# A gathered recommender kernel: two tiles of 128, three of 64 and two of 32 rows in place of 32, 128, 128, 128, 64, 32

## The diff under test

The list of tiles is new. Steps of a small tile's first product are run inside products two to six of the tile before it (`ASIDE`: 9 of 13 for the first tile of 64, 7 for each of the next two, 11 for the first tile of 32, 8 for the last), in the bank `first_acc`, with the two feature buffers taken in turn. In all tiles but the last the biases are now given to the rectifying activations, so that these handle one chunk of features each; in the last tile the first bias of each layer is still added by matmuls, and the second by VectorE to the features before the residual. `REDUCED` says how many bags of the next tile VectorE sums within each layer.

```diff
@@ -24,16 +24,17 @@
 REST = P // QUADS
 QUAD = QCHUNKS * P + REST
 
-TILES = [32, 128, 128, 128, 64, 32]
+TILES = [128, 128, 64, 64, 64, 32, 32]
 LAST = len(TILES) - 1
 FIRST_ROW = [sum(TILES[:t]) for t in range(len(TILES))]
 
 
 
-ASIDE = {}
-
-
-REDUCED = {(32, 128): [0, 1, 1, 0], (128, 128): [0, 2, 2, 1], (128, 64): [1, 4, 4, 1], (64, 32): [1, 5, 4, 1]}
+ASIDE = {(128, 64): [1, 2, 2, 2, 2], (64, 64): [1, 1, 2, 1, 2], (64, 32): [1, 3, 3, 2, 2], (32, 32): [1, 2, 2, 2, 1]}
+
+
+REDUCED = {(128, 128): [0, 2, 2, 1], (128, 64): [1, 4, 4, 1], (64, 64): [1, 3, 3, 1], (64, 32): [1, 6, 4, 1],
+           (32, 32): [1, 4, 3, 1]}
 REDUCED_IN = [REDUCED[pair] for pair in zip(TILES, TILES[1:])] + [[0] * 4]
 REDUCED_BEFORE = [0] + [sum(r) for r in REDUCED_IN[:-1]]
 
@@ -269,7 +270,7 @@
 LIN_W = sum(HC) + 3 * FC
 PARAMS = LIN_W + FC
 
-BIAS_ROWS = 2 * LAYERS * QUADS
+BIAS_ROWS = LAYERS * QUADS
 
 
 def of_block(ap, tile, block):
@@ -297,7 +298,7 @@
         by_batch = sb("by_batch", [P, QUADS * QUAD])
         consts = sb("consts", [P, CONSTS])
         params = sb("params", [P, PARAMS])
-        biases = sb("biases", [BIAS_ROWS, QUAD])
+        biases = sb("biases", [BIAS_ROWS, max(HIDDENS) // QUADS])
         lin_b = sb("lin_b", [1, 1])
         y = sb("y", [1, P])
         slots = [sb(f"slot{i}", [P, max(HIDDENS)]) for i in range(SLOTS)]
@@ -355,6 +356,7 @@
         unit_turned = sem("unit_turned")
         unit_added = sem("unit_added")
         unit_ready = sem("unit_ready")
+        residual_ready = sem("residual_ready")
         lin_done = sem("lin_done")
         y_ready = sem("y_ready")
         stored = sem("stored")
@@ -424,6 +426,7 @@
                 dve.wait_ge(unit_turned, u + 1)
                 nc.vector.tensor_tensor(features, turned_ap, features, ALU.add).then_inc(unit_added, 1)
 
+            dve.wait_ge(small_in, 64)
             for tile in ALL:
                 t, m, feat = tile.t, tile.m, feat_of(tile)
                 for k in range(REDUCED_BEFORE[t], FC):
@@ -433,6 +436,12 @@
                     for _ in range(REDUCED_IN[t][n]):
                         add_rows(t + 1, done)
                         done += 1
+                    if n < LAYERS and tile.last:
+
+                        dve.wait_ge(bank_done, banks_before(t, 2 * n + 1))
+                        bias = params[:, B2[n]:B2[n] + FC].unsqueeze(2).to_broadcast([P, FC, m])
+                        nc.vector.tensor_tensor(feat, feat, bias, ALU.add).then_inc(residual_ready, 1)
+                        dve.wait_ge(residual_ready, n + 1)
                     if n < LAYERS:
                         u = units_before(t, 2 * n + 1)
                         for b in tile.f_blocks():
@@ -464,29 +473,30 @@
                 b, u = tile.h_blocks(n)[s], units_before(tile.t, 2 * n) + s
 
                 act.wait_ge(unit_turned, u + 1)
-                if tile.small:
+                if tile.last:
                     last = nc.scalar.activation(of_block(hidden[:, 0:HC[n], 0:tile.m], tile, b),
                                                 by_side(turned[u % 2], tile, b), ACT.Relu)
                 else:
-                    for i in range(b.chunks):
-                        at = B1[n] + b.base + i
-                        last = nc.scalar.activation(hidden[:, b.base + i, :], turned[u % 2][:, i * P:(i + 1) * P],
-                                                    ACT.Relu, bias=params[:, at:at + 1])
+                    for i, (k, _) in enumerate(tile.order([b], HC[n])):
+                        column = (i % b.chunks * tile.side + i // b.chunks) * tile.m
+                        last = nc.scalar.activation(hidden[:, k, 0:tile.m], turned[u % 2][:, column:column + tile.m],
+                                                    ACT.Relu, bias=params[:, B1[n] + k:B1[n] + k + 1])
                 last.then_inc(unit_ready, 1)
 
             def rectify_features(tile, n, s):
                 feat, blocks = feat_of(tile), tile.f_blocks()
 
                 act.wait_ge(unit_added, features_before(tile.t, n) + s + 1)
-                if tile.small and s < len(blocks):
+                if tile.last and s < len(blocks):
                     features = of_block(feat[:, 0:FC - 1], tile, blocks[s])
                     last = nc.scalar.activation(features, features, ACT.Relu)
-                elif tile.small:
+                elif tile.last:
                     last = nc.scalar.activation(feat[:, FC - 1], feat[:, FC - 1], ACT.Relu)
                 else:
-                    for k in range(blocks[s].base, blocks[s].base + blocks[s].chunks) if s < len(blocks) else [FC - 1]:
-                        last = nc.scalar.activation(feat[:, k], feat[:, k], ACT.Relu,
-                                                    bias=params[:, B2[n] + k:B2[n] + k + 1])
+                    for k, unit in tile.f_order():
+                        if unit == s:
+                            last = nc.scalar.activation(feat[:, k], feat[:, k], ACT.Relu,
+                                                        bias=params[:, B2[n] + k:B2[n] + k + 1])
                 last.then_inc(unit_ready, 1)
 
             act.wait_ge(small_in, 64)
@@ -561,19 +571,14 @@
                                             ident[:, j * m:(j + 1) * m], start=True, stop=True)
                 last.then_inc(unit_turned, 1)
 
-            def add_bias(tile, p, s):
-
-                n, b, m = p // 2, tile.blocks_of(p)[s], tile.m
-                quad = QUAD if p % 2 else HIDDENS[n] // QUADS
+            def add_bias(tile, n, s):
+
+                b, m, quad = tile.h_blocks(n)[s], tile.m, HIDDENS[n] // QUADS
                 for j in range(tile.side):
-                    at = j * QUADS // tile.side * quad + b.first
-                    for column in range(0, b.width, quad):
-                        row = (0 if p % 2 else LAYERS * QUADS) + n * QUADS + (at + column) // quad
-                        width, first = min(b.width, quad), (at + column) % quad
-                        last = nc.tensor.matmul(sum_of(tile, p, s)[j * m:(j + 1) * m, column:column + width],
-                                                ident[0:BIAS_ROWS, row:row + 1].to_broadcast([BIAS_ROWS, m]),
-                                                biases[:, first:first + width], start=column == 0, stop=False)
-                return last
+                    row = n * QUADS + j
+                    nc.tensor.matmul(sum_of(tile, 2 * n, s)[j * m:(j + 1) * m, 0:b.width],
+                                     ident[0:BIAS_ROWS, row:row + 1].to_broadcast([BIAS_ROWS, m]),
+                                     biases[:, b.first:b.first + b.width], start=True, stop=False)
 
             def first_step(tile, k, stop):
 
@@ -584,7 +589,8 @@
                 pe.wait_ge(slab_in[HOMES[use]], 16 * loads(use))
                 for j in range(tile.side):
                     last = nc.tensor.matmul(first_acc[j * tile.m:(j + 1) * tile.m, 0:share], feat_of(tile)[:, k],
-                                            slab[:, j * share:(j + 1) * share], start=False, stop=stop)
+                                            slab[:, j * share:(j + 1) * share],
+                                            start=k == 0 and not tile.last, stop=stop)
                 return last
 
             def product(tile, p):
@@ -597,6 +603,7 @@
                 source = hidden[:, :, 0:m] if p % 2 else feat_of(tile)
                 share = (IN_DIM if p % 2 else HIDDENS[n]) // side
                 before, ends = len(blocks) - 1, len(order) - 1
+                biased = tile.last and p % 2 == 0
 
                 def arrive(at):
                     k, unit = order[at]
@@ -625,27 +632,21 @@
                         column = j * share + blocks[s].first
                         last = nc.tensor.matmul(acc[s][j * m:(j + 1) * m, 0:blocks[s].width], source[:, k],
                                                 weights[:, column:column + blocks[s].width],
-                                                start=at == 0 and not tile.small, stop=at == ends)
-                        if p % 2 and at == s == j == 0 and not tile.small:
+                                                start=at == 0 and not biased, stop=at == ends)
+                        if p % 2 and at == s == j == 0:
 
                             last.then_inc(slabs_used, 1)
                     return last
 
-                if tile.small and head:
-                    begun = add_bias(tile, p, 0)
-                    if p % 2:
-
-                        begun.then_inc(slabs_used, 1)
+                if biased and head:
+                    add_bias(tile, n, 0)
                 for i, (at, s) in enumerate(steps):
                     if i == head:
                         if p:
                             turn(tile, p - 1, len(tile.blocks_of(p - 1)) - 1)
-                        if tile.small:
+                        if biased:
                             for later in range(1 if head else 0, len(blocks)):
```

(16 more changed lines are left out.)

## What the kernel has to compute

```
x: (512, 26, 8) indices into emb_table (125000, 64), float32; HIDDENS = (1024, 1024, 512); IN_DIM = 26 * 64 = 1664
pooled = emb_table[x].sum(axis=2)
feat = pooled.reshape(512, 1664)
for w1, b1, w2, b2 in three layers:            # w1 (1664, h), w2 (h, 1664)
    h = relu(feat @ w1 + b1)
    feat = relu(h @ w2 + b2 + feat)
return sigmoid(feat @ lin_w + lin_b)           # (512, 1)
```

## Where the time went without the edit

| what | before |
|---|---|
| time, median of 3 runs | 1111.78 us (1111.61 to 1114.2) |
| the profiled execution's own time | 1109.61 us |
| its span | 1107.6 us |
| mean granted TensorE clock | 0.794 |
| PE (TensorE matmul) busy | 598.6 us, 54% |
| PEld (TensorE weight load) busy | 317.4 us, 29% |
| DVE (VectorE) busy | 127.1 us, 11% |
| ACT (ScalarE) busy | 123.5 us, 11% |
| POOL (GpSimd) busy | 785.7 us, 71% |
| DMA moved | 147.81 MB, mean 133 GB/s |
| chain that ended last, by engine | POOL 48%, PE 26%, issue 16%, unknown queue 6%, DMA 4% |

### Profiler output for the unedited kernel

One profiled execution on the slowest core, in us unless ns is written; L12 is line 12 of the kernel. 1 busy time (PEld: TensorE's weight loads), 2 busy tenths in 40 slices (PEclk: granted clock), 3 DMA queues, 4 the chain that ended last, 5 costly groups with the idle time before them and its releaser, 6 DMA issues.

```text
span 1107.6 us, 9237 instructions
## 1 busy us (share of the span) xinstructions
PE 598.6 (54%) x3689; PEld 317.4 (29%) x3689; DVE 127.1 (11%) x150; ACT 123.5 (11%) x361; POOL 785.7 (71%) x836
## 2 busy tenths in 40 slices
PE   0077730030049999120036999403006999999998
PEld 0034410010015456010013546201002546534446
DVE  0000011001010202100100202201010011201100
ACT  0010110000001222000001213200000212311112
POOL 6777777777777777777777777777777777777400
PEclk9999665565569999656558999856556999999989
DMA  9976631131134526112125345213114362576584
GB/s 358 393 263 232 194 103 26 27 102 26 26 102 121 179 55 216 27 45 84 27 65 158 93 140 187 57 26 102 26 26 122 102 197 63 189 273 208 209 323 164
DMA packets 63596, 147.81 MB, mean 133 GB/s; under 512 B 17447, under 2 KB 17602, under 8 KB 63554
## 3 DMA queue, kind: packets, MB, share of 16 engines
q1 hardware_dynamic: 34312, 102.87, 26.1%
q0 software_dynamic: 26624, 27.32, 12.4%
q10 hardware_dynamic: 2618, 17.04, 4.0%
HBM read 147.16 MB, written 0.00 MB: 133 GB/s over the span
## 4 chain that ended last, share of the span: by engine, by line
POOL 48%; PE 26%; issue 16%; another core or an unknown queue 6%; DMA 4%; ACT 1%; DVE 1%; SPq 0%; ACTq 0%
POOL rows L401 48%; PE acc L626 18%; DMA slot<-w 3%; PE first_acc L586 3%; PE turned L552 2%; PE acc L573 2%; PE turned L538 1%; PE lin_ps L705 0%; ACT by_batch L460 0%; DVE bags L417 0%; ACT hidden L473 0%; PE first_acc L573 0%; DMA rows<-table,idx_all 0%; DVE feat L425 0%
## 5 line engine op out<-in xcount | busy, mean ns | idle before, releaser
L401 POOL DMA_INDIRECT rows<-table,idx_all x832 | 785.5, 944 | 256.3 <-issue 252.3
L626 PE MATMUL acc<-w_sb,hidden 128*128 128x416 f32 (+3 forms) x1280 | 248.0, 470 | 5.2 <-ACT hidden L473 5.2
L626 PE MATMUL acc<-slot,feat 128*32 128x128 f32 (+4 forms) x1100 | 229.9, 422 | 15.0 <-DMA slot<-w 14.5
L540 PE MATMUL turned<-consts,bags 128*128 128x128 f32 x39 | 10.5, 407 | 414.3 <-DVE bags L417 414.3
L417 DVE TENSOR_REDUCE bags<-rows 128x128 f32<-128x1024 f32 (+2 forms) x78 | 96.2, 1252 | 527.5 <-DMA rows<-table,idx_all 527.5
L626 PEld LDWEIGHTS acc<-w_sb,hidden 128*32 128x32 f32 (+2 forms) x1280 | 121.6, 156 | 109.3 <-issue 89.2
L626 PEld LDWEIGHTS acc<-slot,feat 128*128 128x128 f32 (+2 forms) x1100 | 118.0, 159 | 107.5 <-issue 87.5
L540 PEld LDWEIGHTS turned<-consts,bags 128*128 128x128 f32 x39 | 6.4, 198 | 420.7 <-DVE bags L417 420.3
L425 DVE TENSOR_TENSOR feat<-turned,feat 128x384 f32<-128x384 f32 (+4 forms) x72 | 32.2, 447 | 450.5 <-PE turned L552 412.4
L452 ACT ACTIVATE feat<-turned 128x32 f32<-128x32 f32 (+3 forms) x51 | 14.2, 280 | 510.8 <-PE turned L540 469.8
L460 ACT ACTIVATE by_batch<-acc 128x416 f32<-128x416 f32 (+4 forms) x82 | 37.7, 460 | 246.7 <-PE acc L626 246.7
(11 more groups left out here) (20 smaller groups left out, 66.0 us busy)
## 6 DMA issues: line engine op xcount, KB each, us to landing
slot<-w SPq DMA_DIRECT2D x150, 512.0 KB, 5.2
slot<-w SPq DMA_DIRECT2D x65, 256.0 KB, 3.6
w_sb<-w ACTq DMA_DIRECT2D x2, 6656.0 KB, 39.0
rows<-table,idx_all POOLq DMA_INDIRECT x832, 2.5
w_sb<-w ACTq DMA_DIRECT2D x1, 3328.0 KB, 59.8
w_sb<-w SPq DMA_DIRECT2D x13, 256.0 KB, 5.9
rows<-w SPq DMA_DIRECT2D x4, 512.0 KB, 9.7
w_sb<-w SPq DMA_DIRECT2D x2, 512.0 KB, 4.7
```

Of the source, the lines that this page charges most:

```text
L401: nc.gpsimd.indirect_dma_start(rows[:, (chunk.begin + g) * DIM:(chunk.begin + g + 1) * DIM], None, table_d, bass.IndirectOffsetOnAxis(ap=i ...
L540: last = nc.tensor.transpose(out, bag, ident)
L626: last = nc.tensor.matmul(acc[s][j * m:(j + 1) * m, 0:blocks[s].width], source[:, k], weights[:, column:column + blocks[s].width], start=a ...
```

## Expected

Gathers bound the kernel until a tile's last bag, then a backlog of products: 918 us, 994, plus 3, first tile of 32 to 1054, last tile's second product at 1060, tail 38, span 1098, time 1101 us; 8 in 10 between 1087 and 1114.

## On the chip

New time over old: 1.0144, so slower.

The changed kernel takes 1128.9 us (median of four runs, 1126.12 to 1132.11), against 1112.97 us for the kernel before beside it: a ratio of 1.0144, 95% interval 1.0113 to 1.0176. It is slower by about 16 us; 1101 us, and faster, had been forecast. The profiled execution is the quickest of the four.

The account below looks back on a forecast made before the run.

Parts of the forecast that it names:

- the start: Last tile of 64: gathered after 728 gathers, at about 912 us, its second product beginning at 918 us.
- the last gather: End of GpSimd's gathers: all 832 are kept, so the last is again issued at about 1042 us.
- the price of everything from there to the last tile: From 918 us: tile of 64 to 994, 3 us, first tile of 32 to 1054, about 6 us, reaching 1060 us.
- The tail behind: Last tile, from its second product at 1060 us to the end: 38 us, giving a span of 1098 us.
- rectifying by chunks: Last tile of 64: many small rectifications and a clock starting low take back about 5 us.
- the clock in the first tile of 32: First tile of 32: the last tile's earlier 39 us, less its low clock and biases, taken as 31 us.
- the waits for slabs: Waits for weights: 12.6 us within the tile of 64's earlier 66.8 us; 10.3 and 8.6 us in the first tile of 32.
- the steps put in between: Next tile's steps: eleven cost some 10 us in the last tile of 64, eight cost 7 in the first of 32.
- The rival named: Slab ring: two streaming tiles in a row, with extra steps, stall it 15 us more, 1116 us; slower overall given 0.14.
- the backlog behind the tile of 128: Products behind the gathers: their backlog sets the end; the last tile's second product began at 1068.32 us with every row there.

## Looking back

### Why the prediction was wrong

**The main cause.** The new list of tiles puts a whole further tile of 32 between the last tile of 64 and the last tile, and that tile costs more than the early start is worth. With the new tiles alone the kernel took 1124.3 us, a ratio of 1.0129 (1.0064 to 1.0193) to the kernel before, and its trace gives the sum: the last tile of 64 starts its second product 67.5 us earlier (919.3 us, 986.8 before), the first tile of 32 takes 74.3 us, and the tile of 64 and the last tile take some 4 us more each, together a span longer by 14.8 us. A good part of the 74.3 us is the stream of all 17 MB of w1 for 32 rows: with that tile's slabs cut to 64 columns, and every matmul kept, the changed kernel took 1114.9 us in place of 1128.9. And it costs so much only at the back: the same seven tiles with one tile of 32 left in front took 1113.3 us. The second cause is the chunkwise rectifying, an activation for each chunk of features with its own bias in place of one wide activation for a unit: with wide activations in all small tiles and the second biases added by VectorE it took 1119.7 us, and with both changed 1104.3 us.

**Right: the start.** The gathers run at 1.25 us each whatever the tiles, and the last tile of 64 was forecast to begin its second product at 918 us. Its first product was turned at 919.8 us, and the matmuls of the second began at 921.6. That the last gather would again be issued at 1042 us was wrong, without harm: it left at 1061.8 us, and no product waited for it.

**Wrong, and the step that failed: the price of everything from there to the last tile, above all of the first tile of 32.** The prediction reached the last tile's second product at 1060 us, 8 us earlier than before; it came at 1088.95. The 29 us lie in these stages:

| stage of the changed kernel | forecast | measured |
|---|---|---|
| last tile of 64, from 918 us to its end | 76 us | 86 us |
| its successor's last steps | 3 us | 6 us |
| first tile of 32, from its second product to its output | 57 us | 70 us |
| rest of the last tile's first product | 6 us | 9 us |

The tail behind was put at 38 us and took 35, so the span came to 1124.0 us and not 1098.

**The mis-sized term: rectifying by chunks.** It was counted, together with a low clock, as about 5 us in the tile of 64 and as nothing in the tile of 32. On the chain it was 19.1 us, about 10 of them in the tile of 64 and 9 in the tile of 32, and TensorE stood still for some 14 us from 914 us on until a unit was rectified. A unit of a tile of 64 takes six activations in 1.55 us, where one of 384 elements took 0.53 us; a tile of 32 takes eight in 1.81 us. VectorE ends its addition, and TensorE can only go on once the last chunk of the unit is rectified. The Trainium skill (VectorE: DVE Perf Modes, the section on the trn2 errata) gives ScalarE a fixed 224 cycles at 1.2 GHz beside one cycle for each element from SBUF, which is an estimate of 0.24 us for 64 elements and 0.51 us for 384; the trace agrees, with 1.55 / 6 = 0.26 us and 0.53 us. In return the bias matmuls went, so this trade by itself was about even: with the new tiles, the steps put in between and the old biases the kernel took 1125.5 us with 19.3 us of bias matmuls and 0.9 us of rectifying on its chain, and the changed kernel has 1.4 and 19.1 us. With the old tiles the new biases lost 0.3% (1117.1 us). The way that saves most of both was there in the last tile's own code; in all small tiles it gave 9 us (1119.7 us).

**Mis-sized too: the clock in the first tile of 32.** The prediction took the last tile's 39 us of before, less its low clock and its biases, as 31 us, that is at a full clock. The changed kernel was granted less through the whole of that tile (us, busy time of PE, PEld, DVE, ACT and POOL, granted clock, DMA share, GB/s):

```profile
1010.00:1021.00 11.00, 10.81 (x136) 5.62 (x137) 0.00 (x0) 0.72 (x3) 8.26 (x10) 0.63 0.42 114
1021.00:1042.00 21.00, 13.34 (x235) 9.63 (x237) 2.22 (x7) 3.94 (x17) 15.82 (x18) 0.67 0.78 281
1042.00:1052.00 10.00, 10.00 (x162) 5.48 (x153) 0.00 (x0) 2.62 (x12) 7.56 (x9) 0.83 0.63 187
1052.00:1069.00 17.00, 11.03 (x156) 6.22 (x152) 1.89 (x6) 4.35 (x20) 8.34 (x9) 0.71 0.83 273
```

TensorE had been busy for 2.55 of the 5.4 us ahead of these. The same 112 matmuls of the second product took 8.20 us in this tile and 5.29 us in the last one, where the clock was 1.00. How much of the 13 us that this tile took beyond its forecast is the clock's, no run shows by itself.

**About right in sum: the waits for slabs, and the steps put in between.** A wait is here a transfer of weights on the chain that ended last; TensorE goes on with landed slabs meanwhile, and stood idle itself for 14.8 of the 37.9 us of such pieces in the changed kernel, and for 3.3 of 18.8 us before. As pieces of the chain 12.6 us were taken for the tile of 64 and 18.9 for the first tile of 32; the changed kernel shows 14.2 and 17.9. The steps of the next tile were put at some 10 and 7 us, to bring the two first products, 14.7 us for the last tile's before, down to 3 and 6 us: a gain of a few microseconds. None was measured. Taking the steps out left the time as it was (1130.2 us), and so did moving them out of the products that stream (1127.0 us). They cost TensorE in one place what they save in another.

**The rival named had the right sign and the wrong cause.** It had the ring of slabs stall 15 us more because of the extra steps, for 1116 us, which is also less than what was measured. The stall comes from the tile itself: the kernel with the new tiles and none of the steps has 45.1 us of waits on its chain, more than the 37.9 us of the changed one.

**What was overlooked: there was little to win in the middle.** The prediction took the backlog behind the tile of 128 as what sets the end. It was 2 us: with the third tile of 128 cut into two of 64, and the tile of 32 left in front, the tile of 64 began its second product at 984.9 us in place of 986.8 and the kernel took 1113.3 us. Seven tiles in that order cost 0.2%, seven tiles with the extra one at the back 1.3%. A tile of 32 at the front streams its weights while the gathers, which set the time there, go on; at the back the same stream is on the path.

**Where the rest is open.** The old tiles with the steps put in between lost 0.4% (1116.9 us). Their trace puts the loss in the tile of 64, whose matmuls are cut up by the steps and run less under transfers; no run tests that by itself.

### What to carry to other kernels

In a pipeline in which weights are streamed again for every tile, the price of a tile falls much less than its rows (with the new tiles alone, from the second product to the end of the sixth, 57 us for 32 rows and 71 us for 64), so cut small only where something slower runs beside it, and keep the extra tile off the end. Before a bias goes from a matmul into an activation, count how many activations one wide one turns into and whether anyone waits for the last of them; an idle engine (here VectorE, ahead of the residual) may take it for less. Before an order is changed to remove a backlog, read the backlog as the time between the last input's landing and the first product that needs it. And before a piece of the chain that names a transfer is called a wait, look at how long the engine itself was idle.

### What the runs showed of the hardware that was not expected

The same matmuls of the last tile ran at two clocks. Two answers on busy time by stretch, the kernel before and the changed kernel, each in the last tile's second product (us, busy time and instructions of PE, PEld, DVE, ACT and POOL, granted clock, DMA share, GB/s):

```profile
1068.00:1080.00 12.00, 12.00 (x177) 6.56 (x181) 0.43 (x2) 1.38 (x4) 0.00 (x0) 0.72 1.01 398
```

```profile
1089.00:1095.50 6.50, 6.50 (x138) 4.26 (x138) 0.43 (x1) 0.67 (x2) 0.00 (x0) 1.00 0.85 304
```

Before, TensorE had been granted its full clock up to 1068.3 us, though it was idle for some 0.8 us of the 6.2 us in which the last slabs of the first product came in and for 0.9 us of the 3 us behind; then the granted clock fell, and the product's 112 matmuls of 256 columns took 8.04 us. After, TensorE had run at 0.65 through the rest of the first product, the clock was whole from the second product on, and the same 112 took 5.29 us. The gain was kept: from the second product to the end of the span the last tile took 39.3 us before and 35.0 us after, with fewer bias matmuls too. The piece of 5.81 us for a slab that follows in the chain is no loss of that size, as TensorE was busy for 5.5 us of it.

VectorE's fixed order holds GpSimd up. In the changed kernel GpSimd stood still for 17.7 us (985.4 to 1003.1 us) early in the gathers of the last tile, since the bags that free the ring are summed between the additions of the tile ahead:

```profile
POOL rows L403 <- DVE bags L419: 17.7, 1, 17.7
```

The last gather left at 1061.8 us, before at 1041.3. The steps that need the last bags ran from 1080 us on, so it did not reach the end of this kernel; an order with quicker tiles might meet it, which no run shows.
